# Decoder layer: a new order for the last attention step, biases and gelu table loaded ahead of the feed-forward part, matmul operands at one place modulo 512 bytes

## What was changed

`LINE` grows from 32 to 128 elements, so that `bias_cols` takes 512 bytes of a partition in place of 128, and b1, one column for a gelu and b2 move to the front of the memory in 512 and 2048 bytes; the tensors behind `bias_cols` thereby start elsewhere. In `last_step` the scores, outputs, shares and transposes get other banks and another order on TensorE, ScalarE and VectorE. b1 and b2 are loaded at the start of the second block, and a gelu on one column runs in `last_step`. The last four residual additions (`second_residual`) move from the end of the second block to the start of the third. There the x2 stores of the last tile come after the loads of chunk 3 of the weights, and TensorE waits for the residual additions before its first `down`.

```diff
-LINE = 32
+LINE = 128
...
-LAST_SCORE_BANK = (0, 1, 2, 3, 5, 6, 7, 4)
-LAST_OUT_BANK = (0, 1, 5, 6)
-LAST_PROJ_BANK = (2, 3, 0, 1)
-FIRST_BANK = (4, 5, 6, 7)
+LAST_SCORE_BANK = (6, 7, 4, 5, 2, 6, 3, 4)
+LAST_OUT_BANK = (7, 6, 4, 6)
+LAST_PROJ_BANK = (0, 1, 2, 7)
+FIRST_BANK = (0, 1, 5, 3)
...
 def decoder_layer_program(nc, x, ctxT, mask, wqkvT, woutT, b_out, xwqT, bq, xwkT, bk, xwvT, bv, xwoT,
...
+        small = sb("small", [P, LINE])
+        b1_col, gelu_table = small[:, 0:FC], small[:, FC:FC + 1]
+        b2_row = sb("b2_row", [P, E])
...
+        b_loaded = sem("b_loaded")
+        proj_done, x2_ready = sem("proj_done"), sem("x2_ready")
 
         def chunks(ap):
...
         def load_x2(sp, t, slot, i):
...
+        def second_residual(dve, b, i, slot, banks=PROJ_BANK):
+            dve.wait_ge(proj_done, NB * b + i + 1)
+            dve.tensor_tensor(resid[:, slot, i, :], bank[banks[i]][:, :], resid[:, slot, i, :], ALU.add
+                              ).then_inc(x2_ready, 1)
...
-                q_done, s2_done, o_done, proj_done = sem("q_done"), sem("s2_done"), sem("o_done"), sem("proj_done")
+                q_done, s2_done, o_done = sem("q_done"), sem("s2_done"), sem("o_done")
...
-                x_biased, x1_ready, x2_ready = sem("x_biased"), sem("x1_ready"), sem("x2_ready")
+                x_biased, x1_ready = sem("x_biased"), sem("x1_ready")
...
+                        sp.dma_start(b1_col, b1).then_inc(b_loaded, 16)
+                        sp.dma_start(b2_row[:, :], b2.partition_broadcast(P)).then_inc(b_loaded, 16)
 
                         def step(a, b, par):
...
-                            for i in range(NB):
+                            silu(b, 2)
+                            silu(b, 3)
+                            for i in range(2):
                                 transpose_high(act, i, FIRST_BANK[i], z3T_done, z3T_hi, 0)
-                            silu(b, 2)
                             o_high(b, 0, LAST_OUT_BANK)
-                            silu(b, 3)
...
+                            act.wait_ge(b_loaded, 32)
+                            act.activation(gelu_table, b1_col[:, 0:1], ACT.Gelu)
+                            transpose_high(act, 2, FIRST_BANK[2], z3T_done, z3T_hi, 0)
+                            w1_high(act, 0)
+                            w1_high(act, 1)
...
-                            w1_high(act, 0)
-                            w1_high(act, 1)
+                            transpose_high(act, 3, FIRST_BANK[3], z3T_done, z3T_hi, 0)
...
-                        def second_residual(b, i, slot, banks=PROJ_BANK):
-                            dve.wait_ge(proj_done, NB * b + i + 1)
-                            dve.tensor_tensor(resid[:, slot, i, :], bank[banks[i]][:, :], resid[:, slot, i, :],
-                                              ALU.add).then_inc(x2_ready, 1)
 
                         def x1_rows(i, par):
...
-                        def mask_and_values(b):
+                        def mask_now(b):
...
+                        def values_low(b):
...
-                                mask_and_values(b)
+                                mask_now(b)
+                                values_low(b)
...
-                                second_residual(b, 0, 1 - par)
-                                second_residual(b, 1, 1 - par)
+                                second_residual(dve, b, 0, 1 - par)
+                                second_residual(dve, b, 1, 1 - par)
                                 next_stats(dve, a + 1, (2, 3))
-                                second_residual(b, 2, 1 - par)
+                                second_residual(dve, b, 2, 1 - par)
...
-                                second_residual(b, 3, 1 - par)
+                                second_residual(dve, b, 3, 1 - par)
...
                         def last_step(b):
...
+                            values_low(b)
                             q_low(b, 1)
-                            mask_and_values(b)
+                            mask_now(b)
...
+                            mask_scores(b, 2, LAST_SCORE_BANK)
+                            mask_scores(b, 3, LAST_SCORE_BANK)
                             q_low(b, 3)
-                            transpose_low(dve, 0, FIRST_BANK[0], z3T_hi, z3T_lo, 0)
-                            transpose_low(dve, 1, FIRST_BANK[1], z3T_hi, z3T_lo, 0)
-                            mask_scores(b, 2, LAST_SCORE_BANK)
+                            mask_scores(b, 4, LAST_SCORE_BANK)
+                            mask_scores(b, 5, LAST_SCORE_BANK)
+                            for i in range(2):
+                                transpose_low(dve, i, FIRST_BANK[i], z3T_hi, z3T_lo, 0)
+                            o_low(b, 0, LAST_OUT_BANK)
+                            mask_scores(b, 6, LAST_SCORE_BANK)
+                            mask_scores(b, 7, LAST_SCORE_BANK)
+                            o_low(b, 1, LAST_OUT_BANK)
                             transpose_low(dve, 2, FIRST_BANK[2], z3T_hi, z3T_lo, 0)
-                            mask_scores(b, 3, LAST_SCORE_BANK)
-                            transpose_low(dve, 3, FIRST_BANK[3], z3T_hi, z3T_lo, 0)
-                            o_low(b, 0, LAST_OUT_BANK)
-                            for j in range(4, PAIRS):
-                                mask_scores(b, j, LAST_SCORE_BANK)
-                            for m in range(1, EC):
-                                o_low(b, m, LAST_OUT_BANK)
...
-                            for i in range(NB):
-                                second_residual(b, i, b % 2, LAST_PROJ_BANK)
+                            o_low(b, 2, LAST_OUT_BANK)
+                            o_low(b, 3, LAST_OUT_BANK)
+                            transpose_low(dve, 3, FIRST_BANK[3], z3T_hi, z3T_lo, 0)
...
                         def last_step(b):
...
-                            pe.wait_ge(q_lo, 2 * (EC * b + 2))
+                            pe.wait_ge(q_lo, 2 * (EC * b + 1))
...
-                            for i in range(NB):
+                            pe.wait_ge(q_lo, 2 * (EC * b + 2))
+                            cross_scores(1, LAST_SCORE_BANK)
+                            for i in range(2):
                                 transposed_rows(pe, z3_ready, 0, i, FIRST_BANK[i], z3T_done)
-                            pe.wait_ge(q_lo, 2 * (EC * b + 4))
-                            cross_scores(1, LAST_SCORE_BANK)
+                            pe.wait_ge(q_lo, 2 * (EC * b + 3))
+                            pe.wait_ge(s2_masked, PAIRS * b + 2)
+                            cross_scores(2, LAST_SCORE_BANK)
...
-                            pe.wait_ge(z3T_lo, 3)
-                            cross_scores(2, LAST_SCORE_BANK)
-                            pe.wait_ge(z3T_lo, 4)
+                            pe.wait_ge(q_lo, 2 * (EC * b + 4))
+                            pe.wait_ge(s2_masked, PAIRS * b + 4)
                             cross_scores(3, LAST_SCORE_BANK)
-                            pe.wait_ge(s2_masked, PAIRS * b + 4)
+                            transposed_rows(pe, z3_ready, 0, 2, FIRST_BANK[2], z3T_done)
+                            pe.wait_ge(s2_masked, PAIRS * b + 6)
+                            cross_output(b, 1, LAST_OUT_BANK)
+                            pe.wait_ge(z3T_lo, 2)
                             pe.wait_ge(o_lo, EC * b + 1)
-                            output_share(0, 0, LAST_PROJ_BANK)
-                            output_share(1, 0, LAST_PROJ_BANK)
-                            cross_output(b, 1, LAST_OUT_BANK)
-                            output_share(2, 0, LAST_PROJ_BANK)
+                            for i in range(NB):
+                                output_share(i, 0, LAST_PROJ_BANK)
+                            pe.wait_ge(s2_masked, PAIRS * (b + 1))
                             pe.wait_ge(o_lo, EC * b + 2)
-                            for i in range(3):
+                            for i in range(NB):
                                 output_share(i, 1, LAST_PROJ_BANK)
-                            output_share(3, 0, LAST_PROJ_BANK)
-                            output_share(3, 1, LAST_PROJ_BANK)
...
+                            transposed_rows(pe, z3_ready, 0, 3, FIRST_BANK[3], z3T_done)
...
-            b2_row = sb("b2_row", [P, E])
...
-            b1_col = sb("b1_col", [P, FC])
...
-            b_loaded, x2_biased = sem("b_loaded"), sem("x2_biased")
+            x2_biased = sem("x2_biased")
...
                 def _(sp):
                     def step(t, more, par):
                         if splits_weights(t):
-                            sp.dma_start(b1_col[:, :], b1).then_inc(b_loaded, 16)
-                            sp.dma_start(b2_row[:, :], b2.partition_broadcast(P)).then_inc(b_loaded, 16)
-                            for i in range(NB):
-                                sp.dma_start(x2_dram[(TILES - 1) * NB + i, :, :], resid[:, (TILES - 1) % 2, i, :]
```

(19 more changed lines are left out.)

## What the kernel has to compute

```python
def attn(x, W_qkv, W_out, b_out):                 # blocks of 128 rows
    q, k, v = split(x @ W_qkv, 3)
    scores = where(causal, q @ k.T * 512 ** -0.5, -inf)        # within a block
    p = exp(scores - max(scores)); p = p / (sum(p) + 1e-6)
    return (p @ v) @ W_out.T + b_out

def xattn(query, ctx, mask, Wq, bq, Wk, bk, Wv, bv, Wo):       # 16 heads of 32
    q, k, v = query @ Wq.T + bq, ctx @ Wk.T + bk, ctx @ Wv.T + bv
    scores = where(mask == 0, -1e9, q @ k.T * 32 ** -0.5)
    return (silu(scores) @ v) @ Wo.T

def ffn(x, w1, b1, w2, b2):
    return gelu(x @ w1 + b1) @ w2 + b2            # exact gelu

x = x + attn(layernorm(x), ...)
x = x + xattn(layernorm(x), ctx, ctx, mask, ...)
x = x + ffn(layernorm(x), ...)
```

## Where the time went without the edit

| | before |
|---|---|
| time, median of 3 runs | 1269.65 us (1269.42 to 1270.09) |
| the profiled execution | 1269.33 us, span 1266.9 us |
| TensorE matmul, busy | 1250.7 us (99%) |
| TensorE weight load, busy | 1039.4 us (82%) |
| VectorE | 665.5 us (53%) |
| ScalarE | 487.4 us (38%) |
| GpSimd | 244.3 us (19%) |
| granted TensorE clock | 1.000 |

### One profiled run, no edit

One profiled execution on the slowest core, in us unless ns is written; L12 is line 12 of the kernel. 1 busy time (PEld: TensorE's weight loads), 2 busy tenths in 40 slices (PEclk: granted clock), 3 DMA queues, 4 the chain that ended last, 5 costly groups with the idle time before them and its releaser, 6 DMA issues.

```text
span 1266.9 us, 15607 instructions
## 1 busy us (share of the span) xinstructions
PE 1250.7 (99%) x5785; PEld 1039.4 (82%) x5785; DVE 665.5 (53%) x1210; ACT 487.4 (38%) x887; POOL 244.3 (19%) x225
## 2 busy tenths in 40 slices
PE   9989999999999999999999999999999999999998
PEld 7878888888888888867888888888888888888887
DVE  7476858585858585856733443333424334433211
ACT  7246555545454545444332222322222322223221
POOL 2303232323232313138601002001001010020000
PEclk9999999999999999999999999999999999999999
DMA  8210202020202020316210010010100100100000
GB/s 294 81 63 13 76 14 75 13 75 12 75 12 75 12 75 12 125 40 210 75 67 1 1 67 1 1 66 0 36 30 0 66 0 0 66 0 0 34 1 34
DMA packets 40486, 60.04 MB, mean 47 GB/s; under 512 B 4224, under 2 KB 14464, under 8 KB 40448
## 3 DMA queue, kind: packets, MB, share of 16 engines
q1 hardware_dynamic: 40448, 59.53, 14.1%
HBM read 41.17 MB, written 18.35 MB: 47 GB/s over the span
## 4 chain that ended last, share of the span: by engine, by line
PE 54%; DMA 1%; SPq 0%; DVE 0%; ACT 0%; issue 0%; DVEq 0%
PE bank L50 18%; PE bank L52 18%; PE bank L51 18%; DMA w_raw<-in_w 0%; DMA x_dram<-resid 0%; DVE resid L1166 0%; SPq L1049 0%; DVE w_parts L185 0%; ACT w_parts L181 0%; SPq L1047 0%; SPq L189 0%; SPq L1046 0%; DVEq L1165 0%; SPq L1056 0%
## 5 line engine op out<-in xcount | busy, mean ns | idle before, releaser
L1156 DVE TENSOR_TENSOR hid_lo<-gelu_out,hid_hi 128x512 fp32r<-128x512 f32 x128 | 98.2, 767 | 399.1 <-ACT gelu_out L1123 399.0
L50 PE MATMUL bank<-zT,w_parts 128*128 128x512 f32 x768 | 299.3, 390 | 4.9 <-DVE zT L150 1.8
L52 PE MATMUL bank<-zT,w_parts 128*128 128x512 f32 x768 | 298.8, 389 | 0.0
L51 PE MATMUL bank<-zT,w_parts 128*128 128x512 f32 x768 | 298.8, 389 | 0.0
L1119 ACT ACTIVATE hid_hi<-bank,b_col 128x512 fp32r<-128x512 f32 x128 | 88.3, 690 | 491.0 <-PE bank L52 491.0
L50 PE MATMUL bank<-w2p_hi,hid_lo 128*128 128x512 f32 x512 | 199.3, 389 | 0.7 <-DVE hid_lo L1156 0.7
L52 PE MATMUL bank<-w2p_hi,hid_hi 128*128 128x512 f32 x512 | 199.2, 389 | 0.0
L51 PE MATMUL bank<-w2p_lo,hid_hi 128*128 128x512 f32 x512 | 199.2, 389 | 0.0
L50 PEld LDWEIGHTS bank<-zT,w_parts 128*128 128x128 f32 x768 | 144.2, 188 | 36.7 <-issue 3.0
L51 PEld LDWEIGHTS bank<-zT,w_parts 128*128 128x128 f32 x768 | 144.2, 188 | 29.8
L52 PEld LDWEIGHTS bank<-zT,w_parts 128*128 128x128 f32 x768 | 144.0, 188 | 29.9
(11 more groups left out here) (141 smaller groups left out, 1811.0 us busy)
## 6 DMA issues: line engine op xcount, KB each, us to landing
x_in<-in_x SPq DMA_DIRECT2D x32, 256.0 KB, 3.7
x_dram<-resid SPq DMA_DIRECT2D x32, 256.0 KB, 2.1
w_raw<-in_w SPq DMA_DIRECT2D x32, 256.0 KB, 3.4
resid<-x_dram SPq DMA_DIRECT2D x32, 256.0 KB, 3.1
out_dram<-resid SPq DMA_DIRECT2D x32, 256.0 KB, 2.1
resid<-in_wqkvT SPq DMA_DIRECT2D x12, 256.0 KB, 4.8
mask_i<-in_mask SPq DMA_DIRECT2D x16, 128.0 KB, 2.6
values_now<-values_dram SPq DMA_DIRECT2D x8, 256.0 KB, 2.8
```

The costliest lines, as they stand in the source:

```text
L50: pe.matmul(out_ap, lhs[1], rhs[0], start=start, stop=False)
L51: pe.matmul(out_ap, lhs[0], rhs[1], start=False, stop=False)
L52: return pe.matmul(out_ap, lhs[0], rhs[0], start=False, stop=stop)
L1156: dve.tensor_tensor(hid[1][:, c % 4, :], gelu_out[:, c % 2, :], f(hid[0][:, c % 4, :]), ALU.subtract).then_inc(hid_lo, 1)
```

## A guess before measuring

TensorE, 99% of busy time at full clock, bounds the kernel; 1.3 + 0.7 + 1.4 + 1.0 = 4.4 us plus 0.2 for alignment gives 1269.65 - 4.6 = 1265.0 us, between 1262.6 and 1267.6.

## On the chip

Change in run time: -0.44%.

| | before | after |
|---|---|---|
| time, median | 1270.09 us (1269.42 to 1270.62, 5 runs) | 1264.12 us (1264.01 to 1264.23, 5 runs) |
| ratio, 95% interval | | 0.9956 (0.9946 to 0.9967) |
| the profiled execution | 1269.33 us, span 1266.9 us | 1264.23 us, span 1261.8 us |
| TensorE matmul, busy | 1250.7 us | 1249.1 us |
| granted TensorE clock | 1.000 | 1.000 |

What follows compares the result with a forecast made beforehand.

Steps and rivals of the forecast that it cites:

- order of the last attention step: In last_step: needing only each score's query chunk, with other matmuls between, returns 1.3 of 2.2 us of low-part waits.
- start of the feed-forward part: After the boundary: early biases and gelu table, chunk 3 before x2 stores, remove 1.4 us of waits plus 1.0 of restarts.
- block boundary: At the change of blocks: moving VectorE's four residual additions (2.73 us) behind it removes about 0.7 of 1.2 us.
- its 1 us for them: Feed-forward start: about 1 us of TensorE restarts should vanish with the waits for hidden low parts and weights.
- The feared price: Behind the boundary: the moved residual additions delay the weight parts on VectorE; part of the slower case, about 1270.5 us.
- alignment: Operands allocated behind the bias columns, self-score matmuls among them: their new places were counted as 0.2 us.
- strongest way to the other side: Shared score banks, delayed weight parts and a new wait eat the gain: about 1270.5 us; slower given 0.03.

## Review

### Why the prediction was right

The main cause is that TensorE, which works 99% of the time, stands still less around the end of the attention part: 5.4 us less in three places, and each comes back when its part alone is undone. The order of the last attention step is worth 2.4 us, the start of the feed-forward part 2.1 us, the block boundary 0.8 us (sum 5.3). Ahead of the three places 0.4 us were lost to a TensorE clock that rose later, so that the profiled executions differ by 5.1 us. Forecast were 4.6 us, from 1269.65 to 1265.0; measured 1264.12.

- **The order of the last attention step** was given 1.3 us, of 2.2 us of listed waits for the low parts of queries and output. Right in kind: with the old order and banks alone put back the kernel took 1266.47 us, and that step 36.38 us in place of 33.95. The waits for the low parts fell from 2.2 us to 1.0 us of other waits, about the 1.3 forecast. The other half came from standstills that the list of waits does not show and from the slow restart after each standstill. About 0.8 us of it lie at three places where the old order waits for low parts of z3 and of the output and VectorE ends them 0.05 us before TensorE goes on. The forecast gave this step nothing for restarts and unlisted gaps, since its 1 us for them stands with the feed-forward start; this is the term that was mis-sized, by 1.1 us.
- **The block boundary** was given 0.7 of 1.2 us, because the engines meet only when VectorE's last additions (2.73 us for four) are done. With the additions alone put back ahead of the boundary it took 1.62 us in place of 0.86. The feared price, that the additions delay VectorE's weight parts behind the boundary, is not there: from the first to the fourth `up`, the matmuls with one chunk of w1 each, TensorE takes 11.0 us with the additions on either side.
- **The start of the feed-forward part** was given 1.4 us of waits for weights and for hidden low parts (those of a gelu's result), and about 1 us of restarts with them, 2.4 us in all. It fell by 2.25 us. Loading the biases and the gelu table late alone costs 0.94 us, storing x2 ahead of weight chunk 3 alone 0.78, both together 2.13. The forecast has the late biases hold back ScalarE. That is so, but with them late TensorE's wait for the first `down` (the matmuls with w2) hangs on a collision too: GpSimd, which also waited for b2, began a subtraction 0.09 us before VectorE's for the first hidden low part, and VectorE's took 1.74 us in place of 0.69. By the trace 0.69 us would have been in time; this was not run. Not separated either is what the early gelu is worth by itself: its table load of 1.28 us lies in the chain only when b2 lands late. In the changed kernel VectorE's first hidden low part ends at 567.12 and the first `down` starts at 570.12, so 3.0 us of slack would cover the load; that is read from the trace and was not run.
- **The alignment** was given 0.2 us. With the old places alone put back the kernel took 1263.87 us, no more than the 1264.12 with the new ones: of the 0.3 to 0.4 us that 112 matmuls gain with the new places, 0.26 are lost again in the 128 that make the value rows, 2 ns longer on average, and no gain is left in the starts of the matmuls. Why those 128 grew is open.
- **The strongest way to the other side**, new waits in the re-ordered step, came true only in small: two waits for GpSimd's low part of the attention, 1.0 us together.

That the sum came so close is in part luck: the last attention step gave 1.1 us more than forecast, and against it stand the alignment, which gave nothing, and the later clock, which no step of the forecast foresaw.

The medians differ by 6.0 us, the profiled executions by 5.1. The profiled execution of before, 1269.33 us, lies below its median; the kernels that store x2 ahead of chunk 3 also spread more (1264.62 to 1266.11 us with the stores first alone, against 1264.01 to 1264.23 for the changed kernel). A TensorE that waits for a DMA would do that; that it is the cause of the 0.9 us was not shown. A lower granted clock does not go with the longer times: two executions of the kernel before at 0.998 took 1269.17 and 1269.44 us, less than its median.

### What to carry to other kernels

Where one engine is busy 99% of the time, what is left lies in the seams: a block boundary waits for the last engine, so work that nobody needs there belongs behind it, and loads that a later stage needs belong ahead of any store whose landing the same queue waits for. What a late load costs can depend on what the late work then runs beside. A listed wait is a lower bound where ends of matmuls are modelled: compare the starts of neighbours with the steady distance (0.227 us here), and add the slow restart. Undo each part alone and compare stages by the starts of the same matmuls; that resolves 0.1 us where the intervals of the ratios here are 1 to 2 us to either side.

### What the runs showed of the hardware

Two subtractions with both operands in SBUF, one on VectorE and one on GpSimd, hold each other up, and the one that starts first keeps its time. With the biases late GpSimd's began at 568.53 and took 1.29 us; VectorE's began 0.09 us behind it and took 1.74 us, to 0.54 us after GpSimd's end. In the changed kernel VectorE's began 0.09 us ahead and took 0.69 us, as it also does with nothing beside it (at 609.70 us), and GpSimd's took 1.75:

```profile
570.60 0.69 DVE L1176 TENSOR_TENSOR hid_lo<-gelu_out,hid_hi 128x512 fp32r<-128x512 f32 x1 [0.47 <-ACT gelu_out L1140]
570.69 1.75 POOL L1108 TENSOR_TENSOR w2p_lo<-w_raw,w2p_hi 128x512 fp32r<-128x512 f32 x1
```

The stretch ahead of `last_step` varied from 524.79 to 525.32 us between kernels that do the same work there. In the changed kernel the first matmuls after the warm-up (nine matmuls from 1.73 us on) start 0.43 us apart, the lower clock level, up to 7.51 us; in the kernel before up to 6.59 us. After the change:

```profile
6.66 0.63 PE L52 MATMUL bank<-part_hi 128*128 128x512 f32 x1
7.08 0.63 PE L50 MATMUL bank<-part_hi,part_lo 128*128 128x512 f32 x1
7.51 0.44 PE L51 MATMUL bank<-part_lo,part_hi 128*128 128x512 f32 x1
7.79 0.40 PE L52 MATMUL bank<-part_hi 128*128 128x512 f32 x1
```

and before:

```profile
6.16 0.61 PE L51 MATMUL bank<-part_lo,part_hi 128*128 128x512 f32 x1
6.59 0.41 PE L52 MATMUL bank<-part_hi 128*128 128x512 f32 x1
6.84 0.40 PE L50 MATMUL bank<-part_hi,part_lo 128*128 128x512 f32 x1
```

The clock rose two matmuls later after the change, which makes up the 0.41 us that this stage lost. The Trainium skill, page "TensorE: Matmul & The Clock Gate", Part 1, says that the moment of this rise varies from run to run. The traces agree: it came at about 7.5 and 6.6 us here, and before 6 us with the biases late.

In three of the eight profiled executions (with the biases late, with x2 stored first, and with both) the clock fell once more: with the biases late the granted clock was 0.57 from 84 to 88 us, after TensorE had been busy for 2.16 of the 4 us before. In the run with the old operand places TensorE was busy for the same 2.16 us and the clock stayed at 1.00. These differences lie ahead of the three places, so they do not touch the stages compared above.
